# Sine attention on one core: angle and rounding in one 64-row contraction, split once per batch row, sines over three banks

## The diff under test

A pair of heads now takes all 128 partitions, 64 rows to a head: 32 rows of the angle with the large number, and the same 32 with the angle negated, so that one 64-row matmul per key block gives angle and rounding. VectorE splits queries and keys once per batch row in natural layout; nine DMAs write the parts to an image in DRAM, and five DMAs per pair of heads load it spread, into one of two buffers. The constant rows of the image are written once. The three-bank sets are two in turn; a half of 160 blocks is 52 sets of three and two of two. The ring of sine tiles has six instead of five. The second attend of a half is done in four pieces among the angles of the next half, and values and projections likewise go between angle sets.

```diff
-SINS = 5
-SETS = 3
-SETS_PER_SINE = 2
+BLOCKS = L // P
+SINS = 6
+SETS = 2
+BANKS_SET = 3
...
+        q_d = nc.dram_tensor("q_image", (H, R, NF, L), F32).ap()
+        k_d = nc.dram_tensor("k_image", (H, 2, R, L), F32).ap()
...
-        q_r = sb("q_r", [P, QPH, NF, L], F32R)
-        k_r = sb("k_r", [P, QPH, 2, G, L], F32R)
-        hi_r = sb("hi_r", [P, 3, L], F32R)
-        xq = sb("xq", [P, QPH, L])
+        qt = sb("qt", [P, 2, NF, L], F32R)
+        kt = sb("kt", [P, 2, L], F32R)
+        q_hi = sb("q_hi", [P, NF, L], F32R)
+        q_lo = sb("q_lo", [P, NF, L], F32R)
+        k_sp = sb("k_sp", [P, 4, L], F32R)
+        xq = sb("xq", [P, L])
...
+        SINES_HALF = UNITS * NF
+        BLOCKS_HALF = SINES_HALF * BLOCKS
+        PAIRS = H // 2
+        PAIRS_HALF = PAIRS // HALVES
+        PAIR_BLOCKS = 2 * NF * BLOCKS
+        SET_SIZES = [BANKS_SET] * (BLOCKS_HALF // BANKS_SET - 1) + [2, 2]
+        SET_AT = [sum(SET_SIZES[:s]) for s in range(len(SET_SIZES) + 1)]
+        SETS_HALF = len(SET_SIZES)
...
+            def write_image(n, part):
+                heads = slice(part * H // 2, (part + 1) * H // 2)
+                rows_p = slice(part * P // 2, (part + 1) * P // 2)
+                sp.wait_ge(b_step, (n + 1) * SPLIT_STEPS)
+                alone(sp, "sync")
+                hi, lo = (t[rows_p, :, :].bitcast(F32).rearrange("p f l -> p (f l)") for t in (q_hi, q_lo))
+                for at, src in ((0, hi), (1, lo), (2, hi)):
+                    sp.dma_start(q_d[heads, HD * at:HD * (at + 1)].rearrange("h r f l -> h r (f l)"), src).then_inc(b_img[part], 16)
+                for c in range(2):
+                    for at, n_k in ((0, 2 * c), (1, 2 * c), (2, 2 * c + 1)):
+                        sp.dma_start(k_d[heads, c, HD * at:HD * (at + 1), :],
+                                     k_sp[rows_p, n_k, :].bitcast(F32)).then_inc(b_img[part], 16)
+            def load_pair(n, pair):
+                slot = pair % 2
+                if pair % PAIRS_HALF == 0:
+                    sp.wait_ge(b_img[pair // PAIRS_HALF], (n + 1) * IMAGE_DMAS * 16)
+                    alone(sp, "sync")
+                for a in range(2):
+                    for c in range(2):
+                        at = P // 2 * a + R * c
+                        sp.dma_start(qt[at:at + R, slot, :, :].bitcast(F32).rearrange("p f l -> p (f l)"),
+                                     q_d[2 * pair + a].rearrange("r f l -> r (f l)")).then_inc(b_ld[slot], 16)
+                sp.dma_start(kt[:, slot, :].bitcast(F32),
+                             k_d[2 * pair:2 * pair + 2].rearrange("h c r l -> (h c r) l")).then_inc(b_ld[slot], 16)
...
-            def angles(b, half, lo, hi):
-                for s in range(lo, hi):
-                    unit, f = order()[s // SETS_PER_SINE]
-                    slot, g = unit // G, unit % G
-                    n = b * SETS_ROW + half * SETS_HALF + s
...
-                        nc.tensor.matmul(o, k_r[:, slot, 0, g, keys], q_r[:, slot, f, :], start=True, stop=False)
-                        mm = nc.tensor.matmul(o, k_r[:, slot, 1, g, keys], q_r[:, slot, f, :], start=False, stop=True)
-                    mm.then_inc(b_t, 1)
...
+            def angle_set(b, half, s):
+                n = b * SETS_ROW + half * SETS_HALF + s
+                pe.wait_ge(b_sin, n - SETS + 1 + SET_CREDIT)
+                for i in range(SET_SIZES[s]):
+                    at = SET_AT[s] + i
+                    m, kb = at // BLOCKS, at % BLOCKS
+                    unit, f = order()[m]
+                    pair = half * PAIRS_HALF + unit // 2
+                    slot, a = pair % 2, unit % 2
+                    if at % PAIR_BLOCKS == 0:
+                        pe.wait_ge(b_ld[slot], (b * PAIRS_HALF + pair // 2 + 1) * PAIR_DMAS * 16)
+                    side = slice(P // 2 * a, P // 2 * (a + 1))
+                    mm = nc.tensor.matmul(ps[:, (s % SETS) * BANKS_SET + i, :], kt[side, slot, P * kb:P * (kb + 1)],
+                                          qt[side, slot, f, :], start=True, stop=True)
+                mm.then_inc(b_t, 1)
...
+            PIECES, VALUES_AT, KEYS_AT, QUERIES_AT = (3, 5, 7, 9), 26, 36, 42
+            def row(b, first, last):
+                for half in range(HALVES):
+                    end = last and half == 1
+                    nb, nh = (b, 1) if half == 0 else (b + 1, 0)
+                    pb, pq = (b - 1, NQ - 1) if half == 0 else (b, QPH - 1)
+                    n_half = b * HALVES + half
+                    for s in range(SETS, SETS_HALF):
+                        angle_set(b, half, s)
+                        if s == PIECES[0]:
+                            pe.wait_ge(b_v, n_half + 1)
+                            if half == 1 and not last:
+                                pe.wait_ge(b_xq, b + 2)
+                        if s in PIECES and not (first and half == 0):
+                            attend(pb, pq, PIECES.index(s))
+                        if s == VALUES_AT and not end:
+                            if first and half == 0:
+                                pe.wait_ge(b_xq, 1)
+                            else:
+                                pe.wait_ge(b_o, n_half * QPH + COPY_CREDIT)
+                            values(BK_A, nh)
+                        if s == KEYS_AT and half == 0 and not last:
+                            project_keys(b + 1)
+                        if s == QUERIES_AT and half == 0 and not last:
+                            pe.wait_ge(b_v, n_half + 2)
+                            project_queries(b + 1)
+                    if not end:
+                        angle_set(nb, nh, 0)
+                        angle_set(nb, nh, 1)
+                    if half == 0 and not last:
+                        pe.wait_ge(b_xk, b + 2)
+                    if end:
+                        pe.wait_ge(b_o, b * NQ + 1 + COPY_CREDIT)
+                    for t in range(TC):
+                        attend(b, QPH * half, t)
...
             def sines(b, half):
                 for s in range(SETS_HALF):
-                    m = s // SETS_PER_SINE
                     n = b * SETS_ROW + half * SETS_HALF + s
-                    if s % SETS_PER_SINE == 0:
-                        before = freed(m - SINS) if m >= SINS else freed(m - SINS + SINES_HALF) - ADDS_HALF
-                        act.wait_ge(b_fma, b * ADDS_ROW + half * ADDS_HALF + before + SINE_CREDIT)
+                    lo, hi = SET_AT[s], SET_AT[s + 1]
+                    begun = [m for m in range(SINES_HALF) if lo <= BLOCKS * m < hi]
+                    if begun:
+                        act.wait_ge(b_fma, b * ADDS_ROW + half * ADDS_HALF + max(slot_freed(m) for m in begun) + SINE_CREDIT)
                     act.wait_ge(b_t, n + 1)
-                    at = (s % SETS_PER_SINE) * SETS_PER_SINE * L
-                    act.activation(sins[:, m % SINS, at:at + SETS_PER_SINE * L].rearrange("p (t l) -> p t l", l=L),
-                                   ps[:, (s % SETS) * SETS_PER_SINE:(s % SETS + 1) * SETS_PER_SINE, :],
+                    bank, at = (s % SETS) * BANKS_SET, lo % (SINS * BLOCKS)
+                    act.activation(ring[:, at:at + hi - lo, :], ps[:, bank:bank + hi - lo, :],
                                    ACT.Sin, scale=-TWO_PI_DOWN).then_inc(b_sin, 1)
...
+            def split(b, first=False):
+                def high(f):
+                    nc.vector.tensor_scalar(q_hi[:, f, :], xq[:, :], s_f[:, f:f + 1], None, ALU.mult).then_inc(b_step, 1)
+                def low(f):
+                    nc.vector.scalar_tensor_tensor(out=q_lo[:, f, :], in0=xq[:, :], scalar=s_f[:, f:f + 1],
+                                                   in1=q_hi[:, f, :].bitcast(F32), op0=ALU.mult, op1=ALU.subtract).then_inc(b_step, 1)
...
+                nc.vector.tensor_copy(k_sp[:, 0, :], xk[:, :]).then_inc(b_step, 1)
...
+                nc.vector.tensor_tensor(k_sp[:, 1, :], xk[:, :], k_sp[:, 0, :].bitcast(F32), ALU.subtract).then_inc(b_step, 1)
+                nc.vector.tensor_scalar(k_sp[:, 2, :], k_sp[:, 0, :].bitcast(F32), -1.0, None, ALU.mult).then_inc(b_step, 1)
...
+                nc.vector.tensor_scalar(k_sp[:, 3, :], k_sp[:, 1, :].bitcast(F32), -1.0, None, ALU.mult).then_inc(b_step, 1)
```

More of the change, by code:

```diff
@@ L49 @@
 TINY = 1e-18
-C_IDENT, C_REP, C_PHIREP = 0, 128, 256
-C_QG, C_QB, C_KG, C_KB, C_KNEG, C_MROW, C_QROW, C_ONE, C_BG, C_BB = range(384, 394)
-NCONST = 394
+C_IDENT, C_SEL = 0, 128
+C_PHIG, C_PHIB, C_MROW, C_KC0, C_KC1, C_BG, C_BB = range(256, 263)
+NCONST = 263
 def constants():
@@ L60, in constants @@
     c[:, C_IDENT:C_IDENT + P] = np.eye(P)
[L61 to L72, removed]
+    r = np.arange(P) % HD
+    for h in range(H):
+        c[h, C_SEL + HD * h:C_SEL + HD * h + 2] = 1.0
+    c[:, C_PHIG] = np.where(r == 0, -1, np.where(r == 1, 1, 0))
+    c[:, C_PHIB] = r == 1
+    c[:, C_MROW] = np.where(r == 2, MAGIC, np.where(r == 3, -MAGIC, 0))
+    c[:, C_KC0] = r < 4
+    c[:, C_KC1] = -1.0 * (r < 2)
```

(213 more changed lines are left out.)

199 lines of the change are left out of this document (89 added, 110 removed).

## The program it belongs to

```python
B, L, D, H, HD = 16, 512, 128, 16, 8            # batch rows, tokens, model width, heads, head width
FREQS = [31.0, 37.0, 41.0, 43.0, 47.0]
x = x + 0.5 * ffn(layernorm(x))                 # ffn: three 128x128 products, bias, tanh
h = layernorm(x)
q, k, v = (split_heads(h @ W.T + b) for W, b in ((Wq, bq), (Wk, bk), (Wv, bv)))
sim = einsum('bhid,bhjd->bhij', q, k) / sqrt(HD) / (abs(temperature) + 0.1)
scores = 0
for fi, freq in enumerate(FREQS):
    scores = scores + alpha[:, fi] * sin(2 * pi * sim / freq + phi[:, fi])
w = sigmoid(scores)
w = w / (w.sum(-1) + 1e-10)
x = x + layernorm(merge_heads(w @ v) @ Wo.T + bo) * gamma + beta
x = x + 0.5 * ffn(layernorm(x))
```

## Baseline

| what | value |
|---|---|
| median of 3 runs (lowest to highest) | 3215.68 us (3213.46 to 3216.86) |
| the profiled execution's own time (its span) | 3213.7 us |
| TensorE matmul busy | 2960.8 us (92%), 13,457 instructions |
| VectorE busy | 3062.8 us (95%), 2,868 instructions |
| ScalarE busy | 3069.0 us (95%), 3,222 instructions |
| DMA, mean over the span | 24 GB/s, 77.33 MB |
| chain that ended last | PE 66%, ACT 22%, issue 8%, DVE 2% |

### Its profile

How to read it: one execution, slowest core, us unless ns; L and a number is a source line. 1 busy time by engine, 2 the same in 40 slices (tenths; PEclk the granted TensorE clock), 3 DMA queues, 4 the chain that set the end, 5 groups by cost and what they waited for, 6 DMA issues and landing times.

```text
span 3213.7 us, 45267 instructions
## 1 busy us (share of the span) xinstructions
PE 2960.8 (92%) x13457; PEld 2189.4 (68%) x13457; DVE 3062.8 (95%) x2868; ACT 3069.0 (95%) x3222; POOL 114.7 (4%) x153
## 2 busy tenths in 40 slices
PE   6899999999999999999999999999999999999968
PEld 4666677666666776666677666667766666677646
DVE  5899999999999999999999999999999999999967
ACT  7899999999999999999999999999999999999966
POOL 4100000000000000000000000000000000000025
PEclk8899999999999999999999999999999999999975
DMA  3100000000000000000000000000000000000043
GB/s 123 60 20 17 18 9 11 20 17 20 17 20 8 10 20 17 20 17 20 15 3 20 17 20 17 20 16 8 13 17 20 17 20 17 9 11 16 17 107 106
DMA packets 50341, 77.33 MB, mean 24 GB/s; under 512 B 13935, under 2 KB 14966, under 8 KB 50038
## 3 DMA queue, kind: packets, MB, share of 16 engines
q1 hardware_dynamic: 50038, 73.68, 9.5%
HBM read 22.19 MB, written 17.89 MB: 12 GB/s over the span
## 4 chain that ended last, share of the span: by engine, by line
PE 66%; ACT 22%; issue 8%; DVE 2%; POOL 1%; DMA 0%; SPq 0%; ACTq 0%; DVEq 0%; POOLq 0%
PE ps L598 31%; PE ps L599 31%; ACT acc L753 10%; ACT sins L745 9%; PE ps L612 2%; ACT acc L705 1%; ACT L753 1%; DVE acc L960 1%; PE ps L519 1%; PE ps L534 1%; PE ps L651 1%; ACT L745 1%; POOL sins L672 0%; PE ps L525 0%; DVE sins L837 0%
## 5 line engine op out<-in xcount | busy, mean ns | idle before, releaser
L745 ACT ACTIVATE sins<-ps 128x1024 f32<-128x1024 f32 x2560 | 2354.5, 1247 | 49.1 <-PE ps L599 48.7
L598 PE MATMUL ps<-q_r,k_r 128*128 128x512 f32 x5120 | 2009.6, 392 | 23.7 <-ACT sins L745 11.6
L599 PE MATMUL ps<-q_r,k_r 128*128 128x512 f32 x5120 | 2003.0, 391 | 0.0
L960 DVE SCALAR_TENSOR_TENSOR acc<-acc,ratio,sins 128x2048 f32<-128x2048 f32 x768 | 1748.5, 2346 | 0.0
L598 PEld LDWEIGHTS ps<-q_r,k_r 128*128 128x128 f32 x5120 | 962.2, 188 | 293.5 <-issue 46.6
L599 PEld LDWEIGHTS ps<-q_r,k_r 128*128 128x128 f32 x5120 | 963.9, 188 | 197.9 <-issue 1.9
L960 DVE SCALAR_TENSOR_TENSOR acc<-sins,ratio 128x2048 f32<-128x2048 f32 x256 | 590.7, 2349 | 61.1 <-ACT sins L745 53.4
L753 ACT ACTIVATE acc<-acc,alpha_s 128x2048 f32<-128x2048 f32 x256 | 488.4, 1990 | 0.4
L612 PE MATMUL ps<-acc,v_s 128*32 128x512 f32 x2048 | 248.9, 629 | 35.3 <-ACT acc L753 34.7
L919 DVE SCALAR_TENSOR_TENSOR q_r<-xq,bs,hi_r 128x512 fp32r<-128x512 f32 x320 | 233.5, 746 | 0.0
L612 PEld LDWEIGHTS ps<-acc,v_s 128*32 128x32 f32 x2048 | 62.2, 116 | 225.3 <-issue 131.5
(11 more groups left out here) (96 smaller groups left out, 876.2 us busy)
## 6 DMA issues: line engine op xcount, KB each, us to landing
k_r<-ks SPq DMA_DIRECT2D x256, 128.0 KB, 2.5
acc<-in_L_attn_x SPq DMA_DIRECT2D x16, 256.0 KB, 2.8
x_scratch<-acc SPq DMA_DIRECT2D x16, 256.0 KB, 2.9
hT_scratch<-acc SPq DMA_DIRECT2D x16, 256.0 KB, 3.0
hT<-hT_scratch SPq DMA_DIRECT2D x16, 256.0 KB, 2.7
oT_scratch<-o_sb SPq DMA_DIRECT2D x256, 16.0 KB
acc<-oT_scratch SPq DMA_DIRECT2D x16, 256.0 KB, 2.8
sins<-rden_scratch SPq DMA_DIRECT2D x16, 256.0 KB, 4.3
```

What stands on the lines that cost most here:

```text
L598: nc.tensor.matmul(o, k_r[:, slot, 0, g, keys], q_r[:, slot, f, :], start=True, stop=False)
L599: mm = nc.tensor.matmul(o, k_r[:, slot, 1, g, keys], q_r[:, slot, f, :], start=False, stop=True)
L745: act.activation(sins[:, m % SINS, at:at + SETS_PER_SINE * L].rearrange("p (t l) -> p t l", l=L), ps[:, (s % SETS) * SETS_PER_SINE:(s % SE ...
L960: ins = nc.vector.scalar_tensor_tensor(out=acc[:, unit, :], in0=before, scalar=ratio[:, h, f - 1:f], in1=sins[:, m % SINS, :], op0=ALU.mul ...
```

## Measured

New time over old: 1.1088, so slower.

| what | before | after |
|---|---|---|
| median (lowest to highest, 4 runs each) | 3216.3 us (3213.5 to 3217.9) | 3564.4 us (3560.7 to 3570.0) |
| ratio, 95% interval | | 1.1088 (1.1072 to 1.1103) |
| span of the profiled execution | 3213.7 us | 3558.9 us |
| TensorE matmuls, mean granted clock in the middle stage | 12,691, 0.97 | 7,530, 0.58 |

The account below looks back on a forecast made before the run. The prediction took the middle stage to be bound by ScalarE. From 3215.7 us it took 67 for three-bank sines and 35 for angle waits, and gave 12 back: about 3125 us, range 3080 to 3260.

Parts of the forecast that it names:

- full loss of clock is less likely: Middle stage, TensorE: some loss of granted clock was held possible, a full fall to 1.2 GHz less likely.
- its rival: Middle stage: TensorE, busy only half the time, falls to 1.2 GHz; kernel near 3430 us; chance of slower 0.26.
- What the low clock costs in this ring: Two-set ring at 1.2 GHz: about 3.05 us for two sets, 1.52 a set, adding 10 us to a half.
- the sum: Whole kernel: 3215.7-67-35+12 = about 3125 us.
- 12 us back: Middle stage: projections between sets and the two-set ring lose perhaps 12 us of the gain.
- The outer stages stay: Stages outside the middle one: claimed unchanged, as were sigmoids and table loads.
- Three banks to a sine: ScalarE's sines: about 1.34 us per three-bank set, saving 2.1 us per half, 67 us over 32 halves.
- the waits of ScalarE for angles: Middle stage: 49 us of waits largely go because the attend is cut into pieces, saving 35 us.
- VectorE off the path: VectorE drops three quarters of its splitting and is off the path.
- DMA hidden: The image's DMAs have some 20 us per pair of heads and should hide.

## Looking back

### Why the prediction was wrong

The prediction was 3125 us (3080 to 3260), faster; the kernel took 3564 us, 1.109 of before.

**The main cause is TensorE's clock, and it is the 64-row contraction that loses it.** In the middle stage the granted clock fell from 0.97 to 0.58, that is, to 1.2 GHz for most of the time. With the contraction spread over all 128 partitions again, by rows of zeros in the keys and with the same number of matmuls and columns, the changed kernel took 3232.7 instead of 3564.4 us at a clock of 0.875. These 332 us are nearly all of the loss of 348.

**The step that failed: that full loss of clock is less likely, "since a slower array is a busier one".** The prediction had this as its rival: TensorE busy for half of the stage may drop to 1.2 GHz, at 3430 us. It weighed only how long TensorE is busy, and not how many rows each matmul contracts over. The runs show otherwise on both sides. The kernel before with one 128-row matmul per block instead of two had as few matmuls as the changed one, and kept a clock of 1.00 in its sine stretches and took 3189 us. The changed kernel with two more 64-row matmuls behind most angle sets was busy for 34 of 34 us and stayed at 0.50 (the same stream also ran at 1.00 for some 25 us before, so 64 rows do not forbid the full clock). The kernel before with its two matmuls contracting over 64 rows was busy for 100 of 100 us at 0.50 in its slow halves, and took 3714 us. The Trainium skill, "TensorE: Matmul & The Clock Gate", section "Part 1: The HAM clock gate", says that the clock is set "based on how busy the PE has been recently", 1.2 GHz idle and 2.4 GHz after sustained matmuls; here busy time alone did not decide it, and the measurement stands.

**What the low clock costs in this ring was sized well.** The estimate was 1.52 us a set for a ring of two at 1.2 GHz; the trace has 5.95 us for four sets, 1.49. What lies above 3430 us is in the main the later start (39.6 us), and values and projections between two sets, which hold ScalarE up by 1.7 to 2.1 us each time where the sum gave 12 us back for them and the ring in the whole; with the clock restored by zeros these waits are gone. The ring matters: with three sets of two banks instead of two of three, at the same mean clock of 0.583, the kernel took 3388 us, 176 less.

**"The outer stages stay" was wrong by 39 us.** The first image, nine writes for each half of the heads, and the first loads from it go out through SyncE's queue before the last stores of the first stage. They stand there from 101.2 to 138.4 us, and ScalarE waits for one of those stores, of hT:

```profile
101.23 0.67 SPq L398 DMA_DIRECT2D q_image<-q_hi  x1
...
105.16 12.07 SPq L401 DMA_DIRECT2D k_image<-k_sp  x6
...
121.59 10.68 SPq L401 DMA_DIRECT2D k_image<-k_sp  x6
132.41 3.23 SPq L413 DMA_DIRECT2D qt<-q_image  x4
...
138.55 0.36 SPq L375 DMA_DIRECT2D x_scratch<-acc  x1
139.02 0.36 SPq L380 DMA_DIRECT2D hT_scratch<-acc  x1
```

```profile
153.34 0.60 ACT L787 ACTIVATE acc<-ps 128x512 f32<-128x512 f32 x1 [35.37 <-DMA hT_scratch<-acc]
```

The late start is in the trace of every run with the image (first sine at 154 to 157 us, against 116 before); no run took it away alone, so that the image's place in the queue is its cause is read from these rows.

**Three banks to a sine: the pace was right, the gain too large.** The prediction had 1.34 us a set and 67 us in all. Where TensorE keeps up, the pace is 1.34 us. But with the clock restored by zeros ScalarE's sines take 2311.1 us in all where they took 2354.5 before, so three banks are worth 43 us and not 67. And the waits of ScalarE for angles, from which 35 us should come, did not go: they are 65.6 us in the same run, against 48.7 before, since at the start of each half the ring of two still waits behind the pieces of the second attend (1.41 and 0.40 us). With the clock restored the 31 halves after the first are together 19.7 us shorter than before, where the sum had about 90 for the whole; and the late start takes more than that, so even this kernel is at 1.0049 of before (1.0032 to 1.0066).

**VectorE off the path, and DMA hidden, held.** VectorE's busy time fell from 3062.8 to 2682.4 us. DMA moves 332 instead of 77 MB, and with the clock restored the halves are no longer than before.

### What to carry to other kernels

Count the rows of the contraction when a matmul is made "cheaper": packing two heads by 64 rows halved TensorE's angle matmuls here and lost its clock, and rows of zeros got most of it back (0.58 to 0.875) without another matmul. Read the granted clock of the very stretch before trusting a matmul's pace, and price the slow pace against the depth of the PSUM ring; at a mean clock of 0.583 a half took 9.4 us longer than before with a ring of two sets, and 4.1 us longer with a ring of three. Work put first in a shared DMA queue delays what stands behind it, also where its own transfers hide.

### What the runs showed of the hardware

- The same stream of 64-row matmuls runs at either clock: in the kernel before with 64 rows, halves of 92 us and of 148 us stand in one execution, and none of the slow ones recovered before its angles were done. What decides is open: in each of the 8 slow halves TensorE had stood idle for 1.3 to 1.8 us just behind the second attend, but so it had in 6 halves that kept the clock. In the changed kernel with additional 64-row matmuls the clock was back at 1.00 between 1084 and 1088 us, when attends, which contract over 128 rows, stood among the angles, and once more at 1152 us, after 41 us at 0.50 and under 64-row matmuls alone.
- At half clock a matmul of 512 columns takes 0.426 us: in the kernel before with 64 rows, two sets of four take 1006.79-1003.38 = 3.41 us. The Trainium skill, in the same page's "Wait — 56ns, not 53.3ns?", has 426.7 ns for 512 columns when cold; the trace agrees.
- ScalarE's pace on 128x1024 sines hardly depends on who feeds it: (2.85-1.02)/2 = 0.915 us when three sets lie ready at the start of a half of the kernel before, and (8.36-1.02)/8 = 0.92 in the changed kernel with three sets of two banks, at half clock. For 128x1536 it is 1.34 us, so a bank costs 0.46 us in twos and 0.45 us in threes.
